# A graph attention layer: the last five macros of the edge loop in another order

## The diff under test

The loop ends one iteration earlier, and macros 47 to 51 are written out. On TensorE the product that takes node values to edges stands first in each of these slots, the turn of the attention values of the next macro comes after it, and the sums come in halves or quarters with the next macro's maxima between them. The bank numbers of macro 50 are loaded in slot 49. The last macro's sums are two: columns 0 to 128 (edge features and count) before its products are there, columns 129 to 264 after. On VectorE the exponents come before the next macro's scan and parts. On ScalarE the exponentials come ahead of the next macro's copies.

```diff
-        LOOPS = (NM - 4) // RING
+        LOOPS = (NM - 6) // RING
+        LAST = LOOPS * RING + 1
...
+            def edge_sums(m, r, round_m, banks):
+                pe.wait_ge(ef_loaded[r], round_m)
+                pe.wait_ge(onehots_widened, m + 1)
+                pe.wait_ge(sums_added, m * MC + 1)
+                with pe.If(banks[MC] < 1):
+                    for bank_ in ps_main:
+                        nc.tensor.matmul(bank_[:, 0:ROW], zeros_b[:, 0:P], zeros_b[:, 0:ROW], start=True, stop=False,
+                                         skip_group_check=True)
+                    for c in range(MC):
+                        o = ps_main[0][:, 0:HF] if c == 0 else ps_pair[:, bass.ds(banks[c] * BANK, HF)]
+                        nc.tensor.matmul(o, S[:, r, c, :], rows[:, r, c, 0:HF], start=False, stop=True, skip_group_check=True)
...
-            for u in range(LOOPS * RING + 1, NM):
-                slot(u, u % RING, (u + 1) % RING, (u // RING + 1) * G16, u + 1 < NM, u + 2 < NM)
+            u, v = LAST, LAST + 1
+            to_edges(u)
+            banks = bank_values(u)
+            turn_runs(v)
+            turn_S(v, v % RING)
+            maxima_to_nodes(v, v % RING)
+            sums(u, u % RING, (u // RING + 1) * G16, banks)
+            for u in range(LAST + 1, NM - 2):
+                v = u + 1
+                to_edges(u)
+                banks = bank_values(u)
+                if v == NM - 2:
+                    banks_v = bank_values(v)
+                turn_el(v, v % RING)
+                turn_S(v, v % RING)
+                turn_runs(v)
+                sums(u, u % RING, (u // RING + 1) * G16, banks, slice(0, MC // 2))
+                maxima_to_nodes(v, v % RING)
+                sums(u, u % RING, (u // RING + 1) * G16, banks, slice(MC // 2, MC))
+            u, v, banks = NM - 2, NM - 1, banks_v
+            to_edges(u)
+            turn_S(v, v % RING)
+            turn_el(v, v % RING)
+            sums(u, u % RING, (u // RING + 1) * G16, banks, slice(0, QC))
+            turn_runs(v)
+            sums(u, u % RING, (u // RING + 1) * G16, banks, slice(QC, 2 * QC))
+            maxima_to_nodes(v, v % RING)
+            sums(u, u % RING, (u // RING + 1) * G16, banks, slice(2 * QC, MC))
+            banks = bank_values(v)
+            to_edges(v)
+            edge_sums(v, v % RING, (v // RING + 1) * G16, banks)
+            node_sums(v, v % RING, banks)
...
+            slot(LAST, LAST % RING, (LAST + 1) % RING, True, True)
+            for u in range(LAST + 1, NM - 1):
+                v = u + 1
+                stage_er(u)
+                take_el(v, v % RING)
+                act.wait_ge(fac_exponent_ready, u + 1)
+                nc.scalar.activation(fac[:, :], fd[:, :], ACT.Exp).then_inc(fac_ready, 1)
+                weights(u, u % RING)
+                place_starts(v)
+                place_ST(v, 0)
+                place_ST(v, 1)
+                masks(v)
+                if v < NM - 1:
+                    starts(v + 1)
+                widen(v, v % RING)
+            slot(NM - 1, (NM - 1) % RING, 0, False, False)
...
+            slot(LAST, LAST % RING, True)
+            for u in range(LAST + 1, NM):
+                soft = Chain(dve, soft_steps, u * SOFT)
+                ks, k0 = node_maxima(u, soft, True, columns(ENG.DVE, ktab, u - 1, MC + 1, KD))
+                add_in(u - 1, ks)
+                exponents_at(u, u % RING, soft)
+                exponents_sloped(soft)
+                exponents_below(soft)
+                exponents_clipped(soft)
+                gs = columns(ENG.DVE, gtab, u, MC, GMAX)
+                if u < NM - 2:
+                    rescale(u, soft, k0, True)
+                    run_maxima(u + 1)
+                    products(u, u % RING, gs, slice(0, MC // 2))
+                    run_parts(u + 1)
+                    products(u, u % RING, gs, slice(MC // 2, MC))
+                else:
+                    rescale(u, soft, k0, True)
+                    products(u, u % RING, gs)
+                    if u < NM - 1:
+                        run_maxima(u + 1)
+                        run_parts(u + 1)
+                assert soft.n == SOFT, soft.n
+                if u + 2 < NM:
+                    build(u + 2, u % RING)
```

More of the change, by code:

```diff
@@ L361, in columns @@
                 skip_runtime_bounds_check_because="the tables are counts that end at the shapes' numbers of tiles")[1]
-        LOOPS = (NM - 4) // RING
+        LOOPS = (NM - 6) // RING
+        LAST = LOOPS * RING + 1
+        assert LAST == NM - 5
         def raw_rows(c, a, n, words):
@@ L602, in bank_values @@
                 return columns(ENG.PE, btab, m, MC + 1, 1, MC + 1)
-            def sums(m, r, round_m, banks):
+            def edge_sums(m, r, round_m, banks):
                 pe.wait_ge(ef_loaded[r], round_m)
                 pe.wait_ge(onehots_widened, m + 1)
-                pe.wait_ge(weight_columns_ready, m + 1)
                 pe.wait_ge(sums_added, m * MC + 1)
                 with pe.If(banks[MC] < 1):
+                    for bank_ in ps_main:
+                        nc.tensor.matmul(bank_[:, 0:ROW], zeros_b[:, 0:P], zeros_b[:, 0:ROW], start=True, stop=False,
+                                         skip_group_check=True)
@@ L611, in sums, with node_sums @@
                     for c in range(MC):
+                        o = ps_main[0][:, 0:HF] if c == 0 else ps_pair[:, bass.ds(banks[c] * BANK, HF)]
+                        nc.tensor.matmul(o, S[:, r, c, :], rows[:, r, c, 0:HF], start=False, stop=True, skip_group_check=True)
+            def node_sums(m, r, banks):
+                pe.wait_ge(weight_columns_ready, m + 1)
+                with pe.If(banks[MC] < 1):
+                    for c in range(MC):
+                        if c % QC == 0:
+                            pe.wait_ge(products_ready, m * MC + (c + QC))
+                        o = ps_main[0][:, HF:ROW] if c == 0 else ps_pair[:, bass.ds(banks[c] * BANK + HF, ROW - HF)]
+                        nc.tensor.matmul(o, S[:, r, c, :], rows[:, r, c, HF:ROW], start=False, stop=True,
+                                         skip_group_check=True).then_inc(columns_summed, 1)
+                with pe.Else():
+                    for c in range(MC):
+                        if c % QC == 0:
+                            pe.wait_ge(products_ready, m * MC + (c + QC))
+                        if c > 0:
+                            pe.wait_ge(sums_added, m * MC + (c + 1))
+                        nc.tensor.matmul(ps_main[0][:, 0:ROW], S[:, r, c, :], rows[:, r, c, 0:ROW],
+                                         start=True, stop=True, skip_group_check=True).then_inc(columns_summed, 1)
@@ L612, in sums @@
+            def sums(m, r, round_m, banks, part=slice(0, MC)):
+                if part.start == 0:
+                    pe.wait_ge(ef_loaded[r], round_m)
+                    pe.wait_ge(onehots_widened, m + 1)
+                    pe.wait_ge(weight_columns_ready, m + 1)
+                    pe.wait_ge(sums_added, m * MC + 1)
+                with pe.If(banks[MC] < 1):
+                    for c in range(MC)[part]:
                         if c % QC == 0:
@@ L622, in sums @@
                                          skip_group_check=True).then_inc(columns_summed, 1)
[L623 to L630, removed]
+                if part.stop == MC:
+                    with pe.Else():
+                        for c in range(MC):
+                            if c % QC == 0:
+                                pe.wait_ge(products_ready, m * MC + (c + QC))
+                            if c > 0:
+                                pe.wait_ge(sums_added, m * MC + (c + 1))
+                            nc.tensor.matmul(ps_main[0][:, 0:ROW], S[:, r, c, :], rows[:, r, c, 0:ROW],
+                                             start=True, stop=True, skip_group_check=True).then_inc(columns_summed, 1)
             def turn_el(m, r):
@@ L865, in _ @@
                     slot(i * RING + (1 + j), (1 + j) % RING, j, True, True)
-            for u in range(LOOPS * RING + 1, NM):
-                slot(u, u % RING, (u + 1) % RING, u + 1 < NM, u + 2 < NM)
+            slot(LAST, LAST % RING, (LAST + 1) % RING, True, True)
[14 more added lines that the diff above has]
+            slot(NM - 1, (NM - 1) % RING, 0, False, False)
             def stage_skip(b):
@@ L1112, in third_part, with node_maxima @@
                 assert parts.n == PARTS, parts.n
-            def slot(u, r, main, begin, ahead):
-                soft = Chain(dve, soft_steps, u * SOFT)
+            def node_maxima(u, soft, main, ks=None):
                 mu_v = mu.rearrange("p (c w) -> p c w", w=H + 1)
@@ L1152, in slot @@
                 soft.done(nc.vector.tensor_copy(carry[:, :], MH[:, :, MC - 1]))
[L1153 to L1156, removed]
+                if ks is None:
+                    ks = columns(ENG.DVE, ktab, u - 1, MC + 1, KD) if main else columns(ENG.DVE, ktab, u, 1, KD)
```

(71 more changed lines are left out.)

## What the kernel has to compute

```python
hf = nfeat @ W_fc
h = hf.reshape(N, H, D)
el = jnp.einsum('nhd,hd->nh', h, attn_l)
er = jnp.einsum('nhd,hd->nh', h, attn_r)
e = jax.nn.leaky_relu(el[src] + er[dst], negative_slope=0.2)
m = jax.ops.segment_max(e, dst, num_segments=N)
ex = jnp.exp(e - m[dst])
denom = jax.ops.segment_sum(ex, dst, num_segments=N)
agg = jax.ops.segment_sum((ex / denom[dst])[:, :, None] * h[src], dst, num_segments=N)
out = agg.reshape(N, H * D) + bias + hf / (indeg + 1.0)[:, None]
esum = jax.ops.segment_sum(efeat @ W_e + b_e, dst, num_segments=N)
x = _layernorm(x + out + esum / jnp.maximum(indeg, 1.0)[:, None])
```

## The kernel as it stood

| What | us |
|---|---|
| median of 3 runs (1096.49 to 1096.99) | 1096.86 |
| the profiled execution | 1094.05 |
| its span | 1092.2 |
| busy in the span: TensorE matmul | 806.0 |
| GpSimd | 764.9 |
| VectorE | 713.2 |
| ScalarE | 518.2 |
| GpSimd's gathers, 766 of 950 ns | 727.4 |

### Its profile

One profiled execution on the slowest core, in us unless ns is written; L12 is line 12 of the kernel. 1 busy time (PEld: TensorE's weight loads), 2 busy tenths in 40 slices (PEclk: granted clock), 3 DMA queues, 4 the chain that ended last, 5 costly groups with the idle time before them and its releaser, 6 DMA issues.

```text
span 1092.2 us, 32419 instructions
## 1 busy us (share of the span) xinstructions
PE 806.0 (74%) x8147; PEld 678.1 (62%) x8148; DVE 713.2 (65%) x2564; ACT 518.2 (47%) x2350; POOL 764.9 (70%) x824
## 2 busy tenths in 40 slices
PE   5656786857877956857787777768787878877885
PEld 5645665746755745756666656657666667666664
DVE  4885675756755845756665766657566667666777
ACT  3663443535443533635453545435354545444366
POOL 6777777777777777777777777777777777775001
PEclk9958787787878877787868877967777676776998
DMA  8554453443534444443534444444435344443823
GB/s 204 143 135 123 107 130 97 115 115 96 132 95 127 119 107 105 114 116 96 134 94 126 107 113 112 126 104 104 123 96 133 97 125 104 117 111 88 228 62 101
DMA packets 179792, 127.84 MB, mean 117 GB/s; under 512 B 27718, under 2 KB 167014, under 8 KB 179638
## 3 DMA queue, kind: packets, MB, share of 16 engines
q1 hardware_dynamic: 151222, 70.01, 22.9%
q0 software_dynamic: 25248, 54.90, 21.8%
q10 hardware_dynamic: 3168, 1.57, 0.5%
HBM read 119.77 MB, written 6.60 MB: 116 GB/s over the span
## 4 chain that ended last, share of the span: by engine, by line
POOL 43%; issue 29%; PE 8%; DVE 7%; DMA 6%; POOLq 3%; ACT 3%; DVEq 1%; ACTq 0%; SPq 0%
POOL G L485 43%; DMA G<-node_table,srcT 5%; PE ps_pair L621 4%; POOLq L508 3%; DVE rows L1207 2%; PE ps_t L598 1%; ACT ST L791 1%; PE ps_st L649 1%; DVE halves L1271 1%; POOL rows L496 1%; DVE acc L1265 1%; DVE Sb L1067 1%; ACT el_now L804 1%; DVEq L359 0%; DMA S<-src 0%
## 5 line engine op out<-in xcount | busy, mean ns | idle before, releaser
L485 POOL DMA_INDIRECT G<-node_table,srcT x766 | 727.4, 950 | 234.1 <-issue 224.0
L621 PE MATMUL ps_pair<-rows,S 128*128 128x265 f32 x1664 | 467.6, 448 | 0.0
L621 PEld LDWEIGHTS ps_pair<-rows,S 128*128 128x128 f32 x1664 | 374.5, 228 | 81.0
L791 ACT ACTIVATE ST<-ps_st 128x1024 bf16<-128x1024 bf16 x104 | 105.7, 1018 | 278.6 <-PE ps_st L649 251.0
L598 PE MATMUL ps_t<-nodes,ST 128*128 128x16 bf16 x2496 | 79.5, 190 | 160.1 <-issue 157.4
L1207 DVE TENSOR_TENSOR rows<-G,ps_e 128x128 f32<-128x128 f32 x832 | 171.7, 284 | 27.6 <-ACT ps_e L827 20.7
L598 PEld LDWEIGHTS ps_t<-nodes,ST 128*128 128x128 bf16 x2496 | 74.9, 103 | 169.9 <-issue 169.8
L804 ACT ACTIVATE el_now<-G 128x8 f32 x832 | 94.2, 201 | 180.5 <-POOLq L478 155.9
L1067 DVE TENSOR_TENSOR Sb<-ps_e,dlocT 128x2048 bf16<-128x2048 f32 x52 | 119.0, 2289 | 0.3 <-DVE rows L1060 0.3
L1075 DVE TENSOR_TENSOR acc<-acc,ps_pair 128x265 f32 x104 | 44.9, 431 | 87.8 <-issue 77.5
L1175 DVE TENSOR_TENSOR zz<-el_now,ps_t 128x128 f32<-128x128 f32 x52 | 14.8, 285 | 130.8 <-PE ps_t L598 110.6
(11 more groups left out here) (272 smaller groups left out, 824.9 us busy)
## 6 DMA issues: line engine op xcount, KB each, us to landing
rows<-edge_attr SPq DMA_DIRECT2D x832, 64.0 KB
G<-node_table,srcT POOLq DMA_INDIRECT x766
node_table<-acc SPq DMA_DIRECT2D x12, 272.0 KB
out<-acc SPq DMA_DIRECT2D x6, 448.0 KB
G<-x SPq DMA_DIRECT2D x4, 448.0 KB, 6.0
G<-node_table SPq DMA_DIRECT2D x4, 448.0 KB, 7.1
acc<-x ACTq DMA_DIRECT2D x6, 256.0 KB, 7.5
acc<-x SPq DMA_DIRECT2D x6, 256.0 KB, 9.0
```

The source lines that it names most:

```text
L485: nc.gpsimd.indirect_dma_start(out=place, out_offset=None, in_=table, in_offset=bass.IndirectOffsetOnAxis(ap=srcT[:, t:t + 1], axis=0)).th ...
L621: nc.tensor.matmul(o, S[:, r, c, :], rows[:, r, c, 0:ROW], start=c == 0, stop=True, skip_group_check=True).then_inc(columns_summed, 1)
L791: nc.scalar.activation(ST[:, h * (MC // 2):(h + 1) * (MC // 2), :].rearrange("p c n -> p (c n)"), ps_st[h][:, :].bitcast(BF16), ACT.Copy). ...
```

## Expected

The prediction took the gathers to set the pace up to macro 48 and fix the values of macros 50 and 51. It summed 0 from the reorder and 2.9 us from the last sums, less 0.3 us: 1094.3 us, range 1090.3 to 1098.3 us.

## On the chip

The edit saved 0.5% of the run time.

The changed kernel takes 1090.43 us (median of 4 runs, 1090.01 to 1090.50) against 1096.92 us for the kernel before (4 runs, 1096.49 to 1097.14): a ratio of 0.995, with a 95% interval of 0.9936 to 0.9964 (the two medians alone give 0.994). Timed again later beside other runs of the kernel before it gave 0.9961 (0.9947 to 0.9976). It is faster, by 0.4 to 0.5%.

A forecast was written before the change was run, and what follows sets the result against it.

The forecast's parts named there:

- the new order of macros 47 to 50: Macro 49's product to edges 6 us sooner, macro 50's exponents about 5 us sooner, all given back by macro 51: 0 us.
- 0.3 us for branches: Cost of the additional branches, about 0.3 us, taken off the 2.9 us gain.
- What gave it back: Macro 50: products before the scan and parts (about 2 us), half the sums before macro 51's maxima on TensorE (about 4 us).
- One premise: Gathers set when ScalarE takes macro 51's attention values, 1009.18 us; the change leaves gathers alone, so they come no earlier.
- the second term: Last macro on TensorE: edge half summed ahead fills 2.89 us of idle time, so sums end about 2.9 us sooner.
- That VectorE would not take the gain away: Last macro: VectorE has 7 us of own work but waits 5.59 us for TensorE afterwards, so the gain reaches the end.
- The strongest way to a slower time: Pieces on TensorE and VectorE hold up macro 51's maxima some 5 us, giving 1099.5 us; slower by over 0.2%: 0.18.

## Review

### Why the prediction was right in direction and too small in size

The forecast was 1094.3 us, a gain of 2.6 us: nothing from the new order of macros 47 to 50, 2.9 us from summing the last macro's edge features (the edge half) ahead, less 0.3 us for branches. The measured time is 1090.43 us, inside the stated range of 1090.3 to 1098.3 us by only 0.13 us, which is luck. By the two measured ratios, 0.995 and 0.9961, the gain is 5.5 and 4.3 us, so the forecast has about half of it or a little more. Part of the 3.9 us between the forecast time and the measured one lies in where it was counted from: the runs of the kernel before that were known then had a median of 1096.86 us, and 43 later ones have medians of 1094.92 us (24 runs) and 1093.75 us (19 runs).

**The main cause is the last macro's sums in two parts, and it was named.** With that part alone (the split) put into the kernel before, the time is 0.9965 of it (0.9953 to 0.9978; 1090.72 us), some 3.8 us less; with the whole change but that part taken out it is 0.9995 (0.9986 to 1.0003). From the first product of macro 51 on VectorE to the first addition of the first block it takes 20.6 us before (19.7 us in a second trace), 15.3 us with the part alone or with everything, 20.8 us with everything but it.

**The new order of macros 47 to 50 brings nothing: right, though not for all the reasons given.** The product to the edges of macro 49 came 9.3 us sooner (990.24 us; 993 us was forecast), the last exponent step of macro 50 4.5 us sooner (1018.40 to 1013.87 us; 5 us was forecast), and the maxima of macro 51 started at 1023.59 us where 1022.4 us was forecast. What gave it back was in part the order, as argued: products and half of the sums now stand in front of macro 51's maxima. In part it was something not foreseen: the bank numbers of macros 49 and 50 are loaded one after the other, and TensorE stands 7.53 us at 991.8 us. With the second load moved to its own slot it stood 3.43 us there, and the last macro's products came 26.4 us after the last gather in place of 29.4 us.

Two more loads of register values stand on the way of macro 51, though the change was meant to put the product to the edges first in each slot: in slot 51 the bank numbers come before it (1.34 us of idle time on TensorE), and on VectorE the column numbers of the products, which VectorE used to read while TensorE brought the values to the edges, now come between the exponents and the products (1.14 us of idle time). From the start of the product to the edges to the first product on VectorE it takes 4.43 to 4.44 us in all four traces with the new order, and 3.30 to 3.50 us in the four with the old one. What moving these two loads would bring was not tried.

One premise was wrong: that the gathers set when the attention values of macro 51 are taken, so that they come no earlier. Before, ScalarE took them at 1009.18 us, 6.1 us after the last gather started, in its own order and with no wait for GpSimd; in the changed kernel it took them 3.9 us after it.

**The step that failed is the size of the second term: "the sums should end about 2.9 us sooner", from filling the idle time.** Counted from the first product of macro 51, they end 5.2 us sooner (4.91 us behind it in place of 10.08 us). The forecast took the 9.01 us that the sums ran for a fixed amount of work. About 1.7 us of it was a low clock (9.01 us at a granted clock of 0.81 against 7.32 us at 1.00), and the granted clock depends on what TensorE did before. The rest, some 3.3 us, is the edge half done ahead (7.32 us against 3.98 us for the half that is left), a little more than the idle time of 2.9 us. The busy time and granted clock of TensorE in the kernel before (stretch, length, busy, clock, DMA share, GB/s), for the sums of macro 50, those of macro 51 and the first block's products:

```profile
1020.20:1027.60 7.40, 7.38 (x33) 1.00 1.16 300
...
1032.42:1041.43 9.01, 9.01 (x34) 0.81 1.01 256
...
1046.97:1049.77 2.80, 2.80 (x6) 0.54 0.00 0
```

The sums of macro 51 in the second trace of the kernel before:

```profile
1035.89:1045.68 9.79, 9.79 (x34) 0.75 1.02 259
```

And in the changed kernel, for the two halves and the first block's products:

```profile
1030.19:1033.90 3.71, 3.71 (x34) 1.00 1.16 299
1033.94:1037.90 3.96, 3.96 (x33) 1.00 1.10 279
1044.67:1046.20 1.53, 1.53 (x6) 1.00 0.00 0
```

Before, the sums of macro 51 follow 2.89 us of idle time and run at a mean clock of 0.81, a mixture of the two levels, 2.4 and 1.2 GHz; the same 32 products of macro 50 took 7.32 us at 1.00. The first block's products ran at 0.54 in this trace, almost wholly at 1.2 GHz, but at 1.00 in the second trace of the same kernel. With the idle time filled by the edge half both stretches run at 1.00. The Trainium skill says, in "TensorE: Matmul & The Clock Gate", section "What's actually happening", that TensorE's clock is throttled by default and that activity releases it. These traces agree: 0.81 and 0.75 behind the idle time, 1.00 where it is filled. That this counts for the time was shown by filling the idle time with products of zeros: the sums took 7.32 us at 1.00, and the kernel 0.9976 of before (0.9966 to 0.9987), more than half of what the split brings by the middle of the intervals, which overlap. From the first product to the first addition that left 17.2 us; summing real columns there gives 15.3 us.

An idle time just ahead is not the only thing that lowers the clock. The sums of macro 50, with only 0.2 us of idle time in front, ran at 0.87 and 0.85 in the traces of the split alone and of the zeros alone. In the kernel with one load of bank numbers moved the edge half ran at 0.70, though it filled the idle time. What decides there stays open.

**That VectorE would not take the gain away was right, and it is now the limit.** It had 5.59 us to wait before the first block's addition; with the change 0.41 us. The sums end at 1037.92 us, but VectorE works without a gap from the first product to the end of the last addition at 1044.17 us, and TensorE, which waits 0.88 us for it, goes on with the first block at 1044.23 us. On the traces' own time axis the sums end 3.5 us sooner and the first addition of the first block comes 3.6 us sooner; counted from the first product, which came 1.7 us later in this trace, these are 5.2 and 5.3 us. In the trace of the split alone the sums end 0.9 us later behind the first product, and the first addition comes 15.3 us behind it all the same, so there is no more to be had by faster sums alone.

**The strongest way to a slower time, the maxima of macro 51 held up by 5 us, came to 1.2 us in the trace, or 0.7 us counted from the last gather.** Its sum is a little off: 1094.3 and 5 us are 1099.3 us, not 1099.5 us. The 0.3 us for branches had no row behind it and can't be seen in these runs.

The two first traces differ by 3.6 us, less than the medians. The kernel before varies from run to run, in its two traces mostly with its gathers: in the second the last one started at 1006.31 us in place of 1003.04 us. Its single runs lie between 1092.3 and 1097.6 us. The first trace was of an execution of 1094.05 us, 2.9 us under the median of the runs timed beside it.

### What to carry to other kernels

Where a chain ends in a large sum that waits for its last operand, split off the columns that need no waiting and do them in the wait; do it first at the last macro, where nothing else fills the time. When such a stretch is costed from a trace, read its granted clock beside its duration: here the sums behind an idle time were listed up to 2.5 us longer than they had to be. Compare more than one trace: the clock of the same stretch differed between traces of the same code. Loads of register values look free in the source; put them where the engine that does them is not the one that others wait for, and look at where a new order leaves them.

### What the hardware showed that was not expected

- 20 products of zeros, 2.43 us of TensorE's time, made the kernel 0.24% faster (0.13 to 0.34%), with nothing else changed.
- Loading 17 numbers into TensorE's registers cost 3.4 to 3.8 us in slots 47, 49 and 50 of the changed kernels, 0.77 us in slot 48 and 1.34 us in slot 51 (idle time "issue" in the trace). What makes the difference was not tried.
- The last of 782 gathers starts 3.3 us apart in two traces of the same kernel. Their median duration is 944 ns in one and 947 ns in the other, some 2.3 us over the 766 of them that read the node table, and the first of these starts 1.0 us later.
